# Half of an attention's softmax units: centred on GpSimd, transposed before the exponential, with Exp at the eviction

**Profiler page.** How to read it: one execution, slowest core, us unless ns; L and a number is a source line. 1 busy time by engine, 2 the same in 40 slices (tenths; PEclk the granted TensorE clock), 3 DMA queues, 4 the chain that set the end, 5 groups by cost and what they waited for, 6 DMA issues and landing times.

```text
span 181.6 us, 4503 instructions; the slowest of 8 cores (173.5 to 181.6 us)
## 1 busy us (share of the span) xinstructions
PE 152.7 (84%) x1690; PEld 119.1 (66%) x1690; DVE 104.7 (58%) x443; ACT 95.7 (53%) x252; POOL 18.0 (10%) x41
## 2 busy tenths in 40 slices
PE   0797997697789999994779999999999966886594
PEld 0474666585779899993535765765665845875493
DVE  1373455136432536473545678779678776896851
ACT  2433456254357335512555868969867923467620
POOL 6300001010030000001000000000001001025430
PEclk9999999799799999998766999999999995799969
DMA  5899999200000000000000000000000000000000
GB/s 114 214 316 323 297 305 356 92 4 2 4 0 0 4 0 0 0 2 4 0 0 0 0 4 0 0 7 0 4 0 0 4 0 2 0 4 0 16 4 14
DMA packets 4021, 9.50 MB, mean 52 GB/s; under 512 B 528, under 2 KB 2464, under 8 KB 3872
## 3 DMA queue, kind: packets, MB, share of 16 engines
q1 hardware_dynamic: 3712, 9.01, 16.0%
q10 hardware_dynamic: 288, 0.20, 0.4%
HBM read 9.08 MB, written 0.13 MB: 51 GB/s over the span
## 4 chain that ended last, share of the span: by engine, by line
PE 67%; DVE 13%; ACT 9%; issue 7%; DMA 2%; DVEq 0%; ACTq 0%
PE bank L1065 8%; PE bank L957 8%; PE bank L1049 7%; PE bank L969 7%; PE bank L879 5%; PE bank L985 4%; ACT soft L636 4%; PE bank L903 3%; PE bank L889 3%; PE bank L1105 3%; DMA xs<-x_in 2%; PE bank L1122 2%; PE bank L764 2%; DVE soft L1342 2%; PE bank L1080 2%
## 5 line engine op out<-in xcount | busy, mean ns | idle before, releaser
L636 ACT ACTIVATE soft<-soft,nmax 128x256 f32<-128x256 f32 x64 | 28.2, 498 | 9.2 <-DVE nmax L1342 9.2
L1342 DVE CUSTOM_DVE_ANT_0 soft<-bank,mbias 128x256 f32<-128x256 f32 x64 | 24.1, 420 | 8.7 <-PE bank L957 8.7
L957 PE MATMUL bank<-k_own,q_s 64*128 64x256 f32 x128 | 23.3, 448 | 2.4 <-DVE v_aug L1263 2.4
L969 PE MATMUL bank<-idt,soft 128*128 128x128 f32 x128 | 21.7, 297 | 0.0
L969 PEld LDWEIGHTS bank<-idt,soft 128*128 128x128 f32 x128 | 14.5, 148 | 9.4 <-ACT soft L636 5.4
L604 ACT ACTIVATE soft<-hid,nmax 128x160 f32<-128x160 f32 (+7 forms) x32 | 10.7, 403 | 18.6 <-DVE nmax L1311 16.5
L1311 DVE CUSTOM_DVE_ANT_0 hid<-bank,shift_bias 128x160 f32<-128x160 f32 (+7 forms) x32 | 8.0, 305 | 16.2 <-PE bank L889 16.2
L1477 DVE SCALAR_TENSOR_TENSOR bs<-bank,comb,bs 128x128 f32<-128x128 f32 x30 | 9.1, 346 | 12.3 <-PE bank L1065 12.1
L957 PEld LDWEIGHTS bank<-k_own,q_s 64*128 64x128 f32 x128 | 10.9, 196 | 8.0 <-issue 3.7
L1049 PE MATMUL bank<-xT,w_s 128*128 128x256 f32 (+1 forms) x64 | 13.6, 357 | 0.1
L1349 DVE COPY pT<-bank 128x512 f32<-128x512 f32 x16 | 11.0, 687 | 4.1 <-PE bank L969 4.1
(11 more groups left out here) (174 smaller groups left out, 271.5 us busy)
## 6 DMA issues: line engine op xcount, KB each, us to landing
w_s<-w_in SPq DMA_DIRECT2D x8, 512.0 KB, 11.3
wm_s<-wm_in SPq DMA_DIRECT2D x1, 1728.0 KB, 19.2
row<-rows_in SPq DMA_DIRECT2D x1, 640.0 KB, 10.1
wf_s<-wf_in SPq DMA_DIRECT2D x1, 512.0 KB, 16.9
wa_s<-wa_in SPq DMA_DIRECT2D x1, 384.0 KB, 15.5
mbias<-mask_s_in SPq DMA_DIRECT2D x1, 256.0 KB, 14.3
mbias<-mask_c_in SPq DMA_DIRECT2D x1, 256.0 KB, 16.2
wa_s<-wa_in SPq DMA_DIRECT2D x1, 192.0 KB, 5.8
```

The costliest lines, as they stand in the source:

```text
L636: t.done(act.activation(p_s[:, m % 3, lo:hi], sc_s[:, m % 3, lo:hi], ACT.Exp, bias=nmax[:, m % HEADS, j:j + 1], scale=-1.0), exped)
L957: pe.matmul(bank_[:, 0:SEQ], q_s[mine, a - 1, P * b:P * (b + 1)], k_own[mine, a - 1, u, :], start=True, stop=True).then_inc(qk, 1)
L969: ins = pe.transpose(bank_[:, to:to + P], p_s[:, e % 3, lo:lo + P], idt[:, :])
L1342: t.done(v.tensor_tensor_reduce(sc_s[:, m % 3, lo:hi], SCORE_BANKS[m % 2][j][:, 0:SEQ], add, -SCALE, BIG, ALU.add, ALU.min, nmax[:, m % HE ...
```

**Starting point.**

| what | value |
|---|---|
| time, median of 3 runs | 182.18 us (181.3 to 184.05) |
| the profiled execution's own time | 183.38 us |
| its span on the slowest core | 181.6 us |
| TensorE matmul busy | 152.7 us (84%) |
| VectorE busy | 104.7 us (58%) |
| ScalarE busy | 95.7 us (53%) |
| GpSimd busy | 18.0 us (10%) |

**Computes.**

```python
def _mha(q_in, k_in, v_in, mask, Wq, bq, Wk, bk, Wv, bv, Wo, bo):
    ...
    scores = jnp.einsum('bhqd,bhkd->bhqk', q, k) / math.sqrt(dk)
    scores = jnp.where(mask == 0, jnp.float32(-1000000000.0), scores)
    attn = jax.nn.softmax(scores, axis=-1)
    ctx = jnp.einsum('bhqk,bhkd->bhqd', attn, v)
    ctx = ctx.transpose(0, 2, 1, 3).reshape(Bsz, Sq, D)
    return ctx @ Wo + bo
```

**Modification.** Even units: GpSimd subtracts the row's minimum from the scores in place, TensorE transposes these centred scores, and ScalarE applies Exp (scale -1) as it takes them out of PSUM. Odd units keep ScalarE's Exp ahead of the transposes. Two units are transposed together, at every odd step (the units three and two steps back). Of four transposed units ScalarE takes three out of PSUM and VectorE the last. The scores have six buffers of their own, and the exponentials of the odd units three. TensorE waits for v at the weighted sums, VectorE makes the self attention's v two steps later, and `TURNS` is another list.

```diff
     if b == 0:
-        run[2:2] = [("v_aug", ALL, 1)]
+        run[4:4] = [("v_aug", ALL, 1)]
...
-        sc_s, p_s = soft[:, 0:3, :], soft[:, 3:6, :]
+        sc_s, p_s = sb("sc_s", [P, 6, 2 * SEQ]), soft[:, 0:3, :]
...
+        def exp_last(e):
+
+            return e % 2 == 0
+
+        def turned_at(u, a):
+
+            return [k for k in (u - 3, u - 2) if 0 <= k < unit_count(a)] if u % 2 else []
+
+        def turn_read_by(e):
+
+            q = e // GROUP
+            return ((pt_act, 3 * q + 1), (pt_act, 3 * q + 2), (pt_act, 3 * q + 3), (pt_dve, q + 1))[e % GROUP]
...
+            def unit(a, u, m0):
+                m = m0 + u
+                if u < unit_count(a) and exp_last(m):
+
+                    g.wait_ge(scored, 2 * (m + 1))
+                    both = sc_s[:, m % 6, :].rearrange("p (j t) -> p j t", j=2)
+                    least = nmax[:, m % HEADS, :].unsqueeze(2).to_broadcast([P, 2, SEQ])
+                    t.done(g.tensor_tensor(both, both, least, ALU.subtract), centred)
...
             def unit(a, u, m0):
-                m, e = m0 + u, m0 + u - 2
-                if 0 <= u - 2 < unit_count(a) and e % 2 == 0:
-
+                m = m0 + u
+                for e in (m0 + k for k in turned_at(u, a)):
+                    if e % GROUP == 3:
+                        continue
                     act.wait_ge(ptT, e + 1)
                     if e >= 2 * GROUP:
                         act.wait_ge(pv, e // GROUP - 1)
-                    t.done(act.activation(pT[:, e % 8, :], turn_bank(e)[:, :], ACT.Copy), pt_act)
-                if u < unit_count(a):
-
-                    if m >= 3:
-                        act.wait_ge(ptT, m - 2)
+                    if exp_last(e):
+                        t.done(act.activation(pT[:, e % 8, :], turn_bank(e)[:, :], ACT.Exp, scale=-1.0), pt_act)
+                    else:
+                        t.done(act.activation(pT[:, e % 8, :], turn_bank(e)[:, :], ACT.Copy), pt_act)
+                if u < unit_count(a) and not exp_last(m):
+
+                    k = m // 2 % 3
+                    if m >= 6:
+                        act.wait_ge(ptT, m - 5)
                     for j in range(2):
                         lo, hi = score_cols(j)
                         act.wait_ge(scored, 2 * m + j + 1)
-                        t.done(act.activation(p_s[:, m % 3, lo:hi], sc_s[:, m % 3, lo:hi], ACT.Exp,
+                        t.done(act.activation(p_s[:, k, lo:hi], sc_s[:, m % 6, lo:hi], ACT.Exp,
                                               bias=nmax[:, m % HEADS, j:j + 1], scale=-1.0), exped)
...
-                if u == 2:
-                    pe.wait_ge(v_ready, vs)
...
-                if 0 <= u - 2 < unit_count(a):
-
-                    pe.wait_ge(exped, 2 * (e + 1))
+                for e in (m0 + k for k in turned_at(u, a)):
+                    if exp_last(e):
+                        pe.wait_ge(centred, e // 2 + 1)
+                        src = sc_s[:, e % 6, :]
+                    else:
+                        pe.wait_ge(exped, 2 * (e // 2 + 1))
+                        src = p_s[:, e // 2 % 3, :]
                     bank_ = turn_bank(e)
                     free(bank_)
                     for tc in range(TILES):
                         for j in range(2):
                             lo = score_cols(j)[0] + P * tc
                             to = SEQ * tc + P * j
-                            ins = pe.transpose(bank_[:, to:to + P], p_s[:, e % 3, lo:lo + P], idt[:, :])
+                            ins = pe.transpose(bank_[:, to:to + P], src[:, lo:lo + P], idt[:, :])
                     ins.then_inc(ptT, 1)
-                    read_by(bank_, (pt_dve if e % 2 else pt_act, e // 2 + 1))
+                    read_by(bank_, turn_read_by(e))
...
-                    pe.wait_ge(pt_act, 2 * (q + 1))
-                    pe.wait_ge(pt_dve, 2 * (q + 1))
+                    pe.wait_ge(v_ready, vs)
+                    pe.wait_ge(pt_act, 3 * (q + 1))
+                    pe.wait_ge(pt_dve, q + 1)
```

More of the change, by code:

```diff
@@ L237 @@
 TURNS = [
-    12, 1, 1, 1, 1, 1, 1, 1, 1, 1, 3, 2, 1, 1, 1, 3, 2, 1, 2, 2, 1, 1, 1, 2, 1, 1, 2, 1, 1, 1, 2, 2, 1, 2, 2, 1, 1,
-    1, 3, 2, 1, 2, 3, 2, 1, 1, 1, 1, 2, 1, 1, 1, 2, 1, 1, 2, 2, 1, 1, 1, 2, 1, 1, 1, 3, 2, 1, 1, 1, 1, 1, 2, 1, 2,
-    1, 2, 2, 7, 1, 10,
+    9, 1, 3, 2, 2, 1, 1, 1, 1, 1, 2, 2, 2, 1, 2, 2, 2, 1, 1, 1, 1, 1, 1, 1, 1, 2, 3, 3, 1, 3, 3, 2, 1, 1, 1, 1, 2,
+    1, 1, 1, 2, 2, 1, 1, 5, 2, 1, 2, 2, 1, 1, 1, 2, 1, 3, 2, 2, 2, 1, 1, 2, 2, 1, 2, 3, 3, 1, 2, 1, 6, 1, 11,
 ]
@@ L370, in build @@
         own_even, own_odd, own_memory = sem("own_even"), sem("own_odd"), sem("own_memory")
-        qk, scored, exped, ptT = sem("qk"), sem("scored"), sem("exped"), sem("ptT")
+        qk, scored, exped, ptT, centred = sem("qk"), sem("scored"), sem("exped"), sem("ptT"), sem("centred")
         pt_act, pt_dve, pv = sem("pt_act"), sem("pt_dve"), sem("pv")
@@ L535, in _ @@
             last = Last()
-            for kind, b, arg, n, _, _ in STEPS:
+            for kind, b, arg, n, _, first in STEPS:
+                if kind == "unit":
+                    unit(*arg, first)
                 if kind == "m1":
@@ L1331, in unit @@
             def unit(b, a, u, m0):
-                m, e = m0 + u, m0 + u - 2
+                m = m0 + u
                 if u < unit_count(a):
-                    if m >= 3:
-                        v.wait_ge(exped, 2 * (m - 2))
+                    if m >= 6 and exp_last(m):
+                        v.wait_ge(ptT, m - 5)
+                    elif m >= 6:
+                        v.wait_ge(exped, 2 * ((m - 6) // 2 + 1))
                     for j in range(2):
@@ L1341, in unit @@
                         add = mbias[:, a - 1, b, :]
-                        t.done(v.tensor_tensor_reduce(sc_s[:, m % 3, lo:hi], SCORE_BANKS[m % 2][j][:, 0:SEQ], add, -SCALE, BIG,
+                        t.done(v.tensor_tensor_reduce(sc_s[:, m % 6, lo:hi], SCORE_BANKS[m % 2][j][:, 0:SEQ], add, -SCALE, BIG,
                                                       ALU.add, ALU.min, nmax[:, m % HEADS, j:j + 1]), scored)
-                if 0 <= u - 2 < unit_count(a) and e % 2:
+                for e in (m0 + k for k in turned_at(u, a)):
+                    if e % GROUP != 3:
+                        continue
                     v.wait_ge(ptT, e + 1)
```

**Outcome.** The edit saved 3.5% of the run time.

The changed kernel takes 175.9 us (median of 4 runs, 175.5 to 176.8) against 182.4 us before (median of 4). The ratio is 0.965, with a 95% interval of 0.955 to 0.975. In some executions one die runs at a lower granted clock; every ratio here leaves these out, so that it can differ from the quotient of two medians.

What follows compares the result with a forecast made beforehand. TensorE was taken as busiest (9.79 of 10 us at 120 to 130 us), ScalarE fullest behind it; 182.2 - 2.4 (lighter ScalarE) - 1.2 (wait for v) - 1.0 (clock) = 177.6 us, range 173.5 to 182.0 us.

Steps and rivals of the forecast that it cites:

- Work off ScalarE and VectorE: Second layer's two attentions: ScalarE 9.4 us less net, VectorE 5.5 us less; a quarter of the 9.4 on the path, 2.4 us.
- The wait for v: TensorE's wait of 2.4 us for v goes, but VectorE keeps the same work in that place: 1.2 us gained.
- The clock: At 90 to 100 us, granted clock 0.66: a shorter pause before it may return 1.0 us of 2.7 us.
- TensorE's own work stays: In the second layer's attentions TensorE's work was taken as unchanged, with no gain or loss counted for it.
- The strongest way to the other side: GpSimd's subtractions and VectorE's score reductions hinder each other in SBUF; some 0.1 us on each of 64 reductions gives 184 us.
- GpSimd's subtraction: 16 subtractions over 512 columns on idle GpSimd, estimated at 1.2 us each, 19 us in all, should stay off the path.
- Exp at the eviction: Exp from PSUM over 512 columns should last about what the copy does; eight more evictions at 590 ns, 4.7 us on ScalarE.

**Why the prediction was right, and which of its terms were not.**

The main cause: nearly half of the gain comes from TensorE's clock at the start of the units (a unit is the scores of two heads; the second layer has 32). In the kernel before, TensorE waited at the third step for v and stood still for 2.4 us. On all 8 cores the granted clock then was at 0.50, where it had been near 1.00, and up to six groups of matmuls took 1.04 to 1.22 us instead of 0.59 and 0.63. A kernel that kept every wait and only filled the pause with 11 matmuls of no use shows that this is the clock and not the wait: its way from the first score matmul to the end took 89.8 us instead of 92.9, 3.1 us less. With v made two steps later and waited for at the weighted sums, and nothing else changed, the way took 89.5 us (ratio of the times 0.981), and the clock stayed at 1.00: TensorE then makes the third unit's scores in that time and stands still for 0.2 and 1.0 us only. The whole change reached 86.0 us; with v alone put back where it was, it took 88.2. So v is worth 3.4 us of the 6.9 us from one side and 2.2 us from the other. The Trainium skill, "TensorE: Matmul & The Clock Gate", Part 1, has two states of the clock gate, 1.2 and 2.4 GHz; the trace agrees, with 0.50 and 1.00 in windows of 2 us.

The other half is GpSimd's centring, the pairing and the order, which depend on each other. Added one after the other to the kernel with v later (89.5 us): the new order of steps 90.5, transposing two units together with six score buffers 88.2, the centring on GpSimd with Exp at the eviction 86.0. The whole change in the old order stood at 90.3. The part of this that lies behind the last weighted sum has the clock in it too: its mean there is 0.85 in the kernel before and 0.95 in the changed one, and cores of both at 0.90 differ by 0.9 us and not by 2.0.

The terms of the prediction, 182.2 - 2.4 - 1.2 - 1.0 = 177.6 us with a range of 173.5 to 182.0, against a measured 175.9:

- Work off ScalarE and VectorE, 9.4 us less on ScalarE and a quarter of it on the path, 2.4 us: the size came out, but by luck, since no row gave the quarter, and the condition was missing. With every Exp back on ScalarE the way took 2.2 us more. But in the old order the lighter load and the pairing together were worth nothing (90.3 us against 89.5), and the stretch for which the gain was forecast, from the first weighted sum to the last, took 44.6 us before and after: there the pairing and the lighter load only made good what the new order cost. In the changed kernel ScalarE is busy for 6.07 us of the 10 us at 120 to 130 us and no longer near full.
- The wait for v, 1.2 us, because VectorE still has the same work there: right where it was looked for. The kernel with the useless matmuls reached the first weighted sum in 11.1 us and the one with v later in 9.9. Only 0.3 us of this reached the end, so against the kernel's time the term was too large.
- The clock, 1.0 of 2.7 us: this is the step that failed. It measured 3.1 us. The prediction read one window of 10 us with a mean clock of 0.66 and gave only a part of the slow time to the pause. In windows of 2 us the clock is near full before the pause and at 0.50 behind it, so all of the slow stretch belonged to the pause. The mean of 0.66 also counts the pause itself, where the clock was still 0.95; the six slow groups took 6.7 us and would take 3.7 at the full clock, so 3.0 us and not 2.7 were to be had. The prediction also looked at one core only, where all eight had such a stretch.
- "TensorE's own work stays", so the pairing and the new order got no term: the second miss. Pairing alone shortened the start from 9.9 to 8.9 us, since TensorE makes the scores of one more unit ahead of its first transposes, and made up 2.3 us in the new order; the new order cost 1.0 us without it. Net 1.3 us.
- The strongest way to the other side, 184 us, was that GpSimd would slow VectorE's score reductions: they take 421 ns on average, 420 before. It happens to other instructions, though, as told below.
- GpSimd's subtraction was put at 1.2 us and took 1.04; Exp at the eviction was put at the price of the copy and took 595 ns against 590.

What stays open is the share of the pairing apart from the six score buffers, how much another order, fitted to the kernel with v later, would have given there without GpSimd, and why the clock behind the last weighted sum is higher in the changed kernel.

**What to carry to other kernels.**

A wait that stands on TensorE for a few microseconds is to be priced with the clock behind it: look at TensorE's own idle stretch and not at the chain's, at the granted clock in windows of 2 us on each side of it, compare a group there with the same group later, and see whether other cores have it too. A few useless matmuls in the pause test it at once. A producer that isn't needed until later should be waited for where it is used. And a change of structure and the order of steps belong together: with v later, the new order alone lost 1.0 us, the new structure alone 0.8, and both gained 3.5 us, so a structure that seems to give nothing in the old order isn't refuted by that.

**What the runs showed of the hardware that was not expected.**

The clock fell with an idle stretch of TensorE of 2.4 us on all 8 cores, in the kernel before and in the changed one with v put back. It did not fall where the scores of one unit split that stretch, into 0.2 and 1.0 us (v later) or 0.2 and 0.2 us (changed kernel), nor where useless matmuls filled it. So one unit's scores in the middle of the pause (with v later), or 11 matmuls that nobody needs, went with an end that came about 3 us earlier.

GpSimd's subtraction hinders VectorE, but not the score reductions, which read one operand from PSUM. Timeline of the changed kernel, core 7 (start us, length us, engine, line):
```profile
136.21 0.35 DVE L1271 SCALAR_TENSOR_TENSOR ns<-x1s,mv,row 128x128 f32<-128x128 f32 x1
...
136.38 1.08 POOL L552 TENSOR_TENSOR sc_s<-sc_s,nmax 128x512 f32<-128x512 f32 x1 [2.23 <-DVE nmax L1375]
...
136.59 1.01 DVE L1275 SCALAR_TENSOR_TENSOR ns<-ns,rstd,row 128x128 f32<-128x128 f32 x1
137.53 0.41 DVE L1375 CUSTOM_DVE_ANT_0 sc_s<-bank,mbias 128x256 f32<-128x256 f32 x1
```
The norm's second step reads two tensors from SBUF. It lasts 1.01 us instead of 0.35 and ends only after GpSimd is done at 137.46. On each of the 8 cores three of the twelve norm steps overlap a subtraction in this way; they last 0.66, 0.66 and 1.01 us, and each ends 0.15 us after it. With every Exp on ScalarE, and no work of GpSimd beside it, the same second step took 350 to 354 ns in all six places of every core. The Trainium skill, "GPSIMD Engine Reference", section 1, Specifications, names contention with VectorE instructions that have two SBUF inputs; by that, these slow down and the reductions do not, and the trace agrees with both. The cost is small, since the kernel has only 12 such norm instructions: 3.0 and 2.8 us busy for the two steps on the slowest core, 2.4 and 2.1 before. Whether any of it reached the end is not shown.
